# Two-layer graph network with attention: adjacency and weights laid out by the host instead of transposed on TensorE, adjacency loaded twice

## The chip, the core and the metric

One core of one Trainium2 chip runs the kernel. The metric is the device time of one launch in microseconds (us), the median of several runs. Rearranging the inputs and the result on the host happens outside that time, in this kernel and in the changed one.

## The reference, cut to what matters

64 independent graphs, each with 128 nodes and 256 features per node. `x` is 64x128x256, `adj` is 64x128x128, all float32.

```python
H  = (adj != 0)                        # incidence, per graph 128x128
w  = adj[:, 0, :]                      # first row of each adjacency
Dn = 1/(H @ w);  Be = 1/H.sum(axis=1)
def conv(x, W, b):                     # hypergraph convolution
    return Dn * (H @ (Be * (H.T @ (x @ W.T)))) + b
h  = layer_norm(relu(conv(x, W1, b1))) * gamma + beta      # 512 features
x1 = layer_norm(x + conv(h, W2, b2) + x)                   # 256 features
q, k, v = x1 @ Wq.T + bq, x1 @ Wk.T + bk, x1 @ Wv.T + bv
p  = adj * exp(q @ k.T);  p = p / p.sum(axis=2)
out = layer_norm(x1 + p @ v)
```

The adjacency is used twice: its non-zero pattern and first row build the node matrix at the start of a graph, its values weigh the attention at the end.

## The kernel before

The graphs are worked in 32 pairs (`G = 2`). Most buffers between stages exist once; `x_in`, `adj_in`, `adjT`, `s_mat`, `dn` and `resid` are rings of four pairs (`RING = 4`). There is no automatic scheduler: every engine has its own hand-written program with semaphore waits, and its `iteration(p)` works on several pairs at once, each at another stage. Pair p enters in iteration p, its second convolution runs in iteration p+2, its attention scores in iteration p+3, the weighing and the attention product in iteration p+4, its store in iteration p+5. So pairs 1 to 31 enter in iterations 1 to 31 (pair 0 ahead of them), and iterations 32 to 36 only drain.

The matrices are multiplied in two ways. Those with weights split both operands into a high and a low part of type float32r and make three passes (`three_passes`, lines 298 to 301). The others, among them the node-matrix products (L373, L382, L403), scores (L455) and attention (L465), are plain float32 and appear as two instructions each. Transposes go through TensorE with the identity `ident` and appear as one each.

TensorE's order in an iteration (lines 468 to 483) is:

```python
sh(p.back(2), 1); sh(p.back(2), 0)      # L403, h times node matrix
x1_transposed(p.back(3))                # L422
attention(p.back(4))                    # L465
adj_transposed(p)                       # L363
out2(p.back(2), 1)                      # three passes, w2g, sh
out1(p.back(1), 1); out1(p.back(1), 0)  # three passes, w1T, sx
out2(p.back(2), 0); node_matrix(p)      # L373
z_transposed(p.back(3)); values(p.back(3))
sx(p, 0); sx(p, 1); scores(p.back(3))   # L382, L455
```

`adj_transposed` (L358 to L364) transposes the two adjacencies of a pair into PSUM bank `b_first`. ScalarE copies them to the SBUF ring `adjT` (`copy_adjT`, L547 to L553). VectorE's `incidence` (L742 to L755) reads `adjT` and makes the 0/1 matrix `hT`, the counts and their reciprocals `be` (L753, L755). GpSimd's `first_row` (L962) copies the first row and `edge_weights` (L969) scales `hT` to `hb`; `node_matrix` multiplies the two. GpSimd's `weigh` (L1038) multiplies `adjT` with the exponentials to `pT`, four iterations later.

The second convolution of a pair goes: TensorE `sh` (L403) into PSUM, ScalarE `split_sh` (L586 to L591) writes the high part `sh_hi`, VectorE `split_sh` (L823 to L828) the low part `sh_lo`, and TensorE `out2` (L407) needs both. ScalarE's order after `copy_values` (L617 to L623, waits for TensorE's `values`) is `normalise_h` twice (L583), `exponential` (L631), `split_sx` (L569), `split_sh` of graph 1 (L590), `normalise_y`, `split_sh` of graph 0, `copy_adjT`. VectorE does `split_sx` (L804) and then `split_sh` of graph 1 (L827), `attention`, `incidence`. GpSimd does `weigh`, `first_row`, `beta_term_biased` (L999), `residual` (L1008), `edge_weights`.

All loads and stores of the loop are issued by the SyncE queue (L252 to L276): adjacency two pairs ahead, store five behind, `x` one ahead. With the natural layouts an adjacency transfer has pieces of 512 bytes, one of `x` pieces of 1 KB.

The opening (L279 to L291 for the loads, L486 to L509 for TensorE) transposes W1 (8 transposes, L308), W2 (8, L316) and Wv (4, L354) through PSUM. Its order on TensorE is adjacency 0, W1, node matrix 0, W2, `sx` 0, `beta_w2` (L321 to L327, 8 instructions with the whole of `w2T`), iteration 1, `m_transposed` (L329, Wq times Wk), `bias_products`, Wv, iteration 2. ScalarE copies the transposed W2 to `w2T` and splits W1 and Wv from PSUM.

## Time and profile before

| | us |
|---|---|
| runs: lowest, median, highest of 3 | 490.18, 492.51, 492.52 |
| span of the profiled execution, first to last instruction | 488.5 |
| around that span, if the profiled execution took the median | 4.0 |
| TensorE matmul busy in the span | 465.7 (95%) |
| VectorE, ScalarE, GpSimd busy | 388.6, 289.9, 288.8 |
| bytes moved, mean rate | 23.71 MB, 49 GB/s |

The profile's times count from the first instruction. It gives the span of the profiled execution; what the launch adds around it is taken as the difference to the median. Matmuls are pipelined: the duration printed for one is its latency through the array, and consecutive ones start closer together than that. What one costs the engine is the distance between starts.

### The profile page before, as it was taken

What the parts mean: (1) busy time and instruction counts of PE and PEld (TensorE: products, weight loads), DVE (VectorE), ACT (ScalarE), POOL (GpSimd) and SP (SyncE); (2) the same over time, 40 slices, a digit from 0 to 9 for tenths busy, and PEclk for the clock granted to TensorE, in tenths of its full rate; (3) what the DMA queues carried; (4) which work ended last, traced back from release to release, by engine and by line L of the source; (5) the groups of instructions that cost most, each with busy time, mean ns of one, the idle gap of its engine ahead of it and who ended that gap; (6) DMA issues with size and microseconds to landing.
All of it is one profiled execution on the core that took longest, in us unless ns stands there. A gap on an engine that the chain in (4) does not pass through costs nothing.

```text
span 488.5 us, 11844 instructions
## 1 busy us (share of the span) xinstructions
PE 465.7 (95%) x3448; PEld 438.7 (90%) x3448; DVE 388.6 (80%) x1294; ACT 289.9 (59%) x618; POOL 288.8 (59%) x428
## 2 busy tenths in 40 slices
PE   5979999999999999999999999999999999999971
PEld 5769999999999999999999999999999999999870
DVE  3587888888888888888888888888888888887742
ACT  3445566765566667655665765556667655666642
POOL 2245565567566655666665567666655666676532
PEclk9999999999999999999999999999999999999995
DMA  7311011101112110111111101111110111100001
GB/s 231 114 33 34 3 54 55 36 22 54 56 56 56 54 54 17 36 54 54 54 54 54 30 24 54 54 54 54 54 54 22 31 55 45 45 23 23 23 22 44
DMA packets 29311, 23.71 MB, mean 49 GB/s; under 512 B 2784, under 2 KB 28896, under 8 KB 29280
## 3 DMA queue, kind: packets, MB, share of 16 engines
q1 hardware_dynamic: 28160, 23.34, 15.6%
q8 instruction: 14, 0.23, 0.2%
q10 hardware_dynamic: 1056, 0.00, 0.1%
q0 software_dynamic: 64, 0.00, 0.1%
q14 instruction: 17, 0.14, 0.1%
HBM read 14.95 MB, written 8.39 MB: 48 GB/s over the span
## 4 chain that ended last, share of the span: by engine, by line
PE 89%; DVE 1%; issue 1%; ACT 1%; POOL 0%; ACTq 0%; POOLq 0%; DVEq 0%
PE bank L299 18%; PE bank L300 18%; PE bank L301 18%; PE bank L403 12%; PE bank L465 6%; PE bank L455 5%; PE bank L382 5%; PE bank L422 3%; PE bank L373 3%; PE bank L363 1%; ACT h_norm L583 0%; DVE y_pre L871 0%; POOL ln_rstd L981 0%; DVE ln_stats L779 0%; ACT val L622 0%
## 5 line engine op out<-in xcount | busy, mean ns | idle before, releaser
L981 POOL TENSOR_TENSOR ln_rstd<-ln_ve,neg_half 128x2 f32<-128x2 f32 x96 | 70.0, 729 | 93.7 <-DVE ln_ve L797 93.7
L576 ACT ACTIVATE h_relu<-h_pre 128x512 f32<-128x512 f32 x64 | 40.5, 632 | 103.8 <-DVE h_pre L812 103.6
L299 PE MATMUL bank<-w2g_hi,sh_hi 128*128 128x256 f32 x256 | 74.7, 292 | 0.8 <-DVE sh_lo L827 0.7
L301 PE MATMUL bank<-w2g_hi,sh_lo 128*128 128x256 f32 x256 | 72.2, 282 | 0.0
L300 PE MATMUL bank<-w2g_lo,sh_hi 128*128 128x256 f32 x256 | 72.1, 281 | 0.0
L403 PE MATMUL bank<-s_mat,h_norm 128*128 128x128 f32 x512 | 63.1, 276 | 3.2 <-ACT h_norm L583 3.2
L403 PEld LDWEIGHTS bank<-s_mat,h_norm 128*128 128x128 f32 x512 | 59.7, 192 | 3.8 <-issue 2.9
L583 ACT ACTIVATE h_norm<-h_relu,ln_shift,ln_rstd 128x512 f32<-128x512 f32 x64 | 48.5, 810 | 6.7 <-DVE ln_shift L820 6.7
L966 POOL TENSOR_TENSOR hb<-adjT,zero_row 128x2 f32<-128x2 f32 x32 | 6.5, 202 | 75.7 <-ACT adjT L552 75.7
L299 PEld LDWEIGHTS bank<-w2g_hi,sh_hi 128*128 128x128 f32 x256 | 48.2, 188 | 3.0 <-issue 1.7
L299 PE MATMUL bank<-w1T_hi,sx_hi 128*128 128x512 f32 x128 | 50.9, 397 | 0.0
L300 PE MATMUL bank<-w1T_lo,sx_hi 128*128 128x512 f32 x128 | 50.7, 396 | 0.0
L301 PE MATMUL bank<-w1T_hi,sx_lo 128*128 128x512 f32 x128 | 50.6, 395 | 0.0
L300 PEld LDWEIGHTS bank<-w2g_lo,sh_hi 128*128 128x128 f32 x256 | 48.3, 189 | 1.3
L812 DVE SCALAR_TENSOR_TENSOR h_pre<-bank,dn,b_rows 128x512 f32<-128x512 f32 x64 | 47.6, 745 | 1.1 <-PE bank L301 1.1
L301 PEld LDWEIGHTS bank<-w2g_hi,sh_lo 128*128 128x128 f32 x256 | 48.2, 188 | 0.0
L613 ACT ACTIVATE zT<-bank,small 128x256 f32<-128x256 f32 x64 | 26.9, 472 | 33.5 <-PE bank L301 33.5
L827 DVE TENSOR_TENSOR sh_lo<-bank,sh_hi 128x512 fp32r<-128x512 f32 x64 | 43.8, 684 | 1.4 <-ACT sh_hi L590 1.4
L1008 POOL TENSOR_TENSOR resid<-x_in,beta_term 128x512 f32<-128x512 f32 x32 | 41.6, 1299 | 5.3 <-POOL beta_term L999 4.7
L779 DVE BATCH_NORM_STATS2 ln_stats<-h_relu 128x6 f32<-128x512 f32 x64 | 43.8, 684 | 0.5 <-ACT h_relu L576 0.4
L1035 POOL TENSOR_TENSOR x_bv<-x,bv_rows 128x512 f32<-128x512 f32 x32 | 41.3, 1289 | 3.1 <-DVE y_pre L871 3.1
L999 POOL TENSOR_TENSOR beta_term<-beta_term,b_half 128x512 f32<-128x512 f32 x32 | 41.4, 1294 | 0.0
(107 smaller groups left out, 1339.9 us busy)
## 6 DMA issues: line engine op xcount, KB each, us to landing
x_in<-in_x_dram SPq DMA_DIRECT2D x32, 256.0 KB, 2.9
out_dram<-y SPq DMA_DIRECT2D x32, 256.0 KB, 2.2
adj_in<-in_adj_dram SPq DMA_DIRECT2D x32, 128.0 KB, 2.6
w_nat<-in_L_gnn_W_dram SPq DMA_DIRECT2D x2, 512.0 KB, 5.1
b_rows<-in_L_gnn_b_dram SPq DMA_DIRECT2D x1, 256.0 KB, 7.7
wq_nat<-in_L_gnn_Wq_w_dram SPq DMA_DIRECT2D x1, 256.0 KB, 6.8
wk_nat<-in_L_gnn_Wk_w_dram SPq DMA_DIRECT2D x1, 256.0 KB, 8.1
wv_nat<-in_L_gnn_Wv_w_dram SPq DMA_DIRECT2D x1, 256.0 KB, 6.9
```

Source lines behind the costliest of these rows:

```text
L299: pe.matmul(psum, hi, r_hi, start=start, stop=False)
L300: pe.matmul(psum, hi, r_lo, start=False, stop=False)
L301: return pe.matmul(psum, lo, r_hi, start=False, stop=stop)
L403: last = pe.matmul(b_conv2[g][:, hc * C:(hc + 1) * C], h_norm[:, g, hc * P:(hc + 1) * P], s_mat[:, p.slot, g, 0:C], start=True, stop=True)
L583: act.activation(h_norm[:, g, :], h_relu[:, g, :], ACT.Identity, scale=ln1_rstd[:, g:g + 1], bias=ln1_shift[:, g:g + 1]).then_inc(h_ready[ ...
L779: dve.bn_stats(stats[:, g, :], src[:, g, :]).then_inc(stats_done[g], 1)
L812: dve.scalar_tensor_tensor(h_pre[:, g, :], b_out1[g][:, :], dn[:, p.slot, g:g + 1], b1_rows[:, :], ALU.mult, ALU.add).then_inc(pre1_done[g ...
L827: dve.tensor_tensor(sh_lo[:, g], b_conv2[g][:, :].rearrange("p (c n) -> p c n", c=HC), sh_hi[:, g].bitcast(F32), ALU.subtract).then_inc(sh ...
L981: pool.tensor_tensor(rstd[:, :], ve[:, :], neg_half[:, :], ALU.pow).then_inc(rstd_done, 1)
L999: pool.tensor_tensor(beta_term[:, :, :], beta_term[:, :, :], b2_half[:, :].unsqueeze(1).to_broadcast([P, G, D]), ALU.add).then_inc(beta_bi ...
L1008: pool.tensor_tensor(resid[:, p.slot], x_in[:, p.slot], beta_term[:, :, :], ALU.add).then_inc(resid_ready, 1)
L1035: pool.tensor_tensor(x1_bv[:, :, :], x1[:, :, :], bv_rows[:, :].unsqueeze(1).to_broadcast([P, G, D]), ALU.add).then_inc(x1_bv_ready, 1)
```

## The change

The host hands over the adjacency transposed and grouped by pairs, `x` and the result grouped by pairs, W1, W2 and Wv transposed, and the bias columns as columns. In the kernel:

- All transposes of adjacency (64), W1, W2 and Wv (20) leave TensorE, and with them ScalarE's `copy_adjT` (32), `copy_w2T` (2). `split_w1T` and `split_wvT` read SBUF instead of PSUM.
- `adj_in` now holds the transposed adjacency; `incidence` and `first_row` read it and wait for its transfer. The ring `adjT`, read by `weigh`, is filled by a second transfer of the same data (`load_adj_again`), issued three iterations ahead of its use, as a fourth transfer on SyncE's queue in each iteration.
- `load_adj` waits for the readers `first_row` and `incidence` of four pairs back instead of for the transposes. `node_matrix` takes over the wait for `sx_lo` from `adj_transposed`.
- In the opening, W2 and Wv are loaded by ScalarE's queue; `x` of pair 0 goes second on SyncE's queue, Wq and Wk move forward; TensorE starts with `beta_w2`, and `m_transposed` moves ahead of iteration 1. ScalarE's `split_mT` and `split_wvT` move forward, the latter ahead of `normalise_h` of pair 0. Nothing moves in VectorE's and GpSimd's programs.

```diff
             def load_adj(p):
-                wait(sp, adjT_done, p.back(RING).number + 1)
-                sp.dma_start(adj_in[:, p.slot],
-                             adj_pairs[bass.ds(p.number, 1)].squeeze(0)).then_inc(adj_landed[p.slot], 16)
+                wait(sp, w_ready, p.back(RING).number + 1)
+                for g in range(G):
+                    wait(sp, hT_ready[g], p.back(RING).number + 1)
+                sp.dma_start(adj_in[:, p.slot], adj[bass.ds(p.number, 1)].squeeze(0)).then_inc(adj_landed[p.slot], 16)
+
+            def load_adj_again(p):
+                wait(sp, pT_ready, p.back(RING).number + 1)
+                sp.dma_start(adjT[:, p.slot],
+                             adj[bass.ds(p.number, 1)].squeeze(0)).then_inc(adj_again_landed[p.slot], 16)
...
                     load_x(p.back(-X_AHEAD))
+                if p.back(1).exists():
+                    load_adj_again(p.back(1))
...
             load_adj(pair(0))
-            sp.dma_start(w1_nat[:, :, :], w1.rearrange("(c p) d -> p c d", p=P)).then_inc(w1_landed, 16)
-            sp.dma_start(w2_nat[:, :, :], w2.rearrange("(c p) d -> p c d", p=P)).then_inc(w2_landed, 16)
             load_x(pair(0))
+            sp.dma_start(w1T[:, :, :], w1).then_inc(w1_landed, 16)
             load_adj(pair(1))
+            sp.dma_start(wq_nat[:, :, :], wq_w).then_inc(wqk_landed, 16)
+            sp.dma_start(wk_nat[:, :, :], wk_w).then_inc(wqk_landed, 16)
             sp.dma_start(b1_rows[:, :], b1.partition_broadcast(P)).then_inc(b1_landed, 16)
...
             def beta_w2():
                 pe.wait_ge(beta_landed, 16)
-                pe.wait_ge(w2T_ready, 2)
+                pe.wait_ge(w2_landed, 16)
...
-                    wait(pe, adjT_copied, p.number + 1)
+                    wait(pe, sx_lo_ready, p.back(1).number + 1)
...
                 attention(p.back(4))
-                adj_transposed(p)
                 out2(p.back(2), 1)
...
-            pe.wait_ge(ident_ready, 1)
-            adj_transposed(pair(0))
-            w1_transposed()
+            beta_w2()
             pe.wait_ge(consts_set, 4)
             node_matrix(pair(0))
-            w2_transposed()
             sx(pair(0), 0)
             sx(pair(0), 1)
-            beta_w2()
+            m_transposed()
             pe.wait_ge(w1T_hi_ready, DC)
             pe.wait_ge(w1T_lo_ready, DC)
             iteration(pair(1))
-            m_transposed()
             bias_products()
-            wv_transposed()
...
+            act.dma_start(w2T[:, :, :], w2).then_inc(w2_landed, 16)
+            act.dma_start(wvT[:, :, :], wv_w).then_inc(wv_landed, 16)
...
                 split_sh(p.back(2), 0)
-                copy_adjT(p)
                 split_x1T(p.back(3))
...
-                    wait(dve, adjT_copied, p.number + 1)
-                    for g in range(G):
-                        dve.tensor_scalar(hT[:, g, :], adjT[:, p.slot, g, :], 0.0, None, ALU.not_equal, ALU.add,
+                    wait(dve, adj_landed[p.slot], p.lap * 16 + 16)
+                    for g in range(G):
+                        dve.tensor_scalar(hT[:, g, :], adj_in[:, p.slot, g, :], 0.0, None, ALU.not_equal, ALU.add,
...
-                    wait(pool, adjT_copied, p.number + 1)
-                    pool.tensor_tensor(hb[:, :, C:C + 1], adjT[:, p.slot, :, 0:1], zero_row[:, :].unsqueeze(2),
+                    wait(pool, adj_landed[p.slot], p.lap * 16 + 16)
+                    pool.tensor_tensor(hb[:, :, C:C + 1], adj_in[:, p.slot, :, 0:1], zero_row[:, :].unsqueeze(2),
...
                     wait(pool, exp_done, p.number + 1)
+                    wait(pool, adj_again_landed[p.slot], p.lap * 16 + 16)
                     pool.tensor_tensor(pT[:, :, :], adjT[:, p.slot], e_mat[:, :, :], ALU.mult).then_inc(pT_ready, 1)
```

## Rows read from the trace of the kernel before

**Rows 1.** Stretch view, 240 to 360 us; busy us of each engine, clock, DMA share, GB/s
```profile
240.00:360.00 120.00, 120.00 (x912) 114.38 (x911) 101.55 (x345) 75.61 (x163) 76.30 (x111) 1.00 0.14 44
```

**Rows 2.** Groups by line, the adjacency transposes on TensorE; busy us, mean ns, idle before
```profile
L363 PE MATMUL bank<-ident,adj_in 128*128 128x128 f32 x64 | 12.5, 278 | 3.2 <-DMA adj_in<-in_adj_dram 3.2
```

**Rows 3.** Timeline of TensorE in one loop iteration; start us, duration us, instruction
```profile
249.20 1.04 PE L465 MATMUL bank<-val,pT 128*128 128x258 f32 x4
250.07 0.38 PE L363 MATMUL bank<-ident,adj_in 128*128 128x128 f32 x2
...
250.41 0.28 PE L300 MATMUL bank<-w2g_lo,sh_hi 128*128 128x256 f32 x1
```

**Rows 4.** Timeline of ScalarE in the same iteration
```profile
245.45 0.66 ACT L622 ACTIVATE val<-bank 128x257 f32<-128x257 f32 x2 [0.60 <-PE bank L301]
246.00 1.51 ACT L583 ACTIVATE h_norm<-h_relu,ln_shift,ln_rstd 128x512 f32<-128x512 f32 x2
...
248.38 0.62 ACT L590 ACTIVATE sh_hi<-bank 128x512 fp32r<-128x512 f32 x1
```

**Rows 5.** Timeline of VectorE in the same iteration
```profile
248.65 0.69 DVE L804 TENSOR_TENSOR sx_lo<-bank,sx_hi 128x512 fp32r<-128x512 f32 x1 [0.60 <-ACT sx_hi L569]
249.25 0.68 DVE L827 TENSOR_TENSOR sh_lo<-bank,sh_hi 128x512 fp32r<-128x512 f32 x1
```

**Rows 6.** Timeline of all engines in iteration 32, which has no adjacency to transpose
```profile
445.68 1.29 POOL L999 TENSOR_TENSOR beta_term<-beta_term,b_half 128x512 f32<-128x512 f32 x1
...
446.02 1.04 PE L465 MATMUL bank<-val,pT 128*128 128x258 f32 x4
446.08 0.68 DVE L827 TENSOR_TENSOR sh_lo<-bank,sh_hi 128x512 fp32r<-128x512 f32 x1
...
447.10 0.28 PE L300 MATMUL bank<-w2g_lo,sh_hi 128*128 128x256 f32 x1
```

**Rows 7.** Timeline in iteration 2, where TensorE waits for the same low part
```profile
25.16 0.69 DVE L827 TENSOR_TENSOR sh_lo<-bank,sh_hi 128x512 fp32r<-128x512 f32 x1
...
26.00 0.36 PE L299 MATMUL bank<-w2g_hi,sh_hi 128*128 128x256 f32 x1 [0.22 <-DVE sh_lo L827]
...
26.19 0.28 PE L300 MATMUL bank<-w2g_lo,sh_hi 128*128 128x256 f32 x1
```

**Rows 8.** Timeline of TensorE in the opening
```profile
7.29 1.07 PE L373 MATMUL bank<-hb,hT 128*128 128x130 f32 x4
8.16 1.92 PE L316 MATMUL bank<-ident,w_nat 128*128 128x128 f32 x8
10.09 1.59 PE L382 MATMUL bank<-s_mat,x_in 128*128 128x128 f32 x8
11.51 1.89 PE L325 MATMUL bank<-w2T,beta_col 128*128 128x256 f32 x8
13.24 0.41 PE L363 MATMUL bank<-ident,adj_in 128*128 128x128 f32 x2
...
36.45 0.35 PE L403 MATMUL bank<-s_mat,h_norm 128*128 128x128 f32 x1 [2.54 <-ACT h_norm L583]
```

**Rows 9.** Timeline of VectorE in the opening
```profile
12.41 0.69 DVE L804 TENSOR_TENSOR sx_lo<-bank,sx_hi 128x512 fp32r<-128x512 f32 x1 [0.58 <-ACT sx_hi L569]
...
15.49 0.17 DVE L753 TENSOR_SCALAR be<-count 128x2 f32<-128x2 f32 x1
...
27.25 0.65 DVE L753 TENSOR_SCALAR be<-count 128x2 f32<-128x2 f32 x1
```

**Rows 10.** DMA issues; count, KB each, median us from issue to landing
```profile
w_nat<-in_L_gnn_W_dram SPq DMA_DIRECT2D x2, 512.0 KB, 5.1
wk_nat<-in_L_gnn_Wk_w_dram SPq DMA_DIRECT2D x1, 256.0 KB, 8.1
```

**Rows 11.** Timeline, last small issue ahead of the place of W2 on ScalarE's queue
```profile
1.30 0.53 ACTq L514 DMA_DIRECT2D beta_col<-in_L_gnn_beta_dram  x1
```

**Rows 12.** Stretch view of the first 16 us; busy us of each engine, clock, DMA share, GB/s
```profile
0.00:16.00 16.00, 11.11 (x51) 9.57 (x52) 6.98 (x25) 6.38 (x10) 3.77 (x15) 1.00 0.84 247
```

More of the change, by code:

```diff
@@ L348, in bias_products @@
                 last.then_inc(small_done, 1)
-            def wv_transposed():
-                pe.wait_ge(wv_landed, 16)
-                for dc in range(DC):
-                    for oc in range(DC):
-                        last = pe.transpose(b_val[1][:, dc * D + oc * P:dc * D + (oc + 1) * P],
-                                            wv_nat[:, oc, dc * P:(dc + 1) * P], ident[:, :])
-                last.then_inc(wvT_done, 1)
-            def adj_transposed(p):
-                if p.exists():
-                    wait(pe, adj_landed[p.slot], p.lap * 16 + 16)
-                    wait(pe, sx_lo_ready, p.back(1).number + 1)
-                    for g in range(G):
-                        last = pe.transpose(b_first[:, g * C:(g + 1) * C], adj_in[:, p.slot, g, :], ident[:, :])
-                    last.then_inc(adjT_done, 1)
             def node_matrix(p):
@@ L678, in _ @@
             split_sh(pair(0), 0)
-            copy_adjT(pair(2))
-            split_mT()
-            split_wvT()
             relu(pair(1), 1)
@@ L1091 @@
     r = _run(nc, [arrays], core_ids=[0])
-    return r.results[0]["out_dram"]
+    out = r.results[0]["out_dram"].transpose(0, 2, 1, 3)
+    return _np.ascontiguousarray(out).reshape(inputs["x"].shape)
```

107 lines of the change are left out of this document (41 added, 66 removed).

## The prediction

> **What bounds the kernel now.** I read the stretches first. From 240 to 360 us TensorE's matmuls are busy 120.00 of 120.00 us, while VectorE is at 101.55 and the transfers use 0.14 of the DMA engines [rows 1]. So in the loop TensorE sets the pace, and what leaves it is worth its issue time, as long as nothing else is then late. The second view is the group of the adjacency transposes: 64 of them, 12.5 us busy, 278 ns each [rows 2]. Neither figure is their cost. The timeline gives that: two transposes start at 250.07, attention's four instructions before them at 249.20, the second instruction of `out2` at 250.41 [rows 3]. Attention's four start 250.07 - 249.20 = 0.87 us ahead, 258 columns at two instructions each, 0.22 apart, so a 256-column instruction of the faster three-pass kind is about half of that, 0.12. The first `out2` instruction is then worth 250.29, and the two transposes took 250.29 - 250.07 = 0.22 us.
>
> The third reading is the one on which I lean: what does `out2` need, and when is it there? Its low part `sh_lo` ends at 249.25 + 0.68 = 249.93 [rows 5], 0.48 us ahead of the second `out2` instruction [rows 3]. Where TensorE visibly waited for this tile, in iteration 2, `sh_lo` ended at 25.85 and the second instruction started at 26.19, 0.34 us behind [rows 7]. So 0.34 is the shortest distance seen and the slack in the loop is 0.48 - 0.34 = 0.14 us. That is less than the 0.22 us that leave ahead of it.
>
> Can `sh_lo` come earlier in the changed kernel? It hangs on a chain that starts with TensorE's `values`: ScalarE copies the values at 245.45, normalises h twice from 246.00, does e_mat and sx_hi, and sh_hi from 248.38 to 249.00, with no idle time marked ahead of any but the first [rows 4]. VectorE makes sx_lo when sx_hi is there, waiting 0.60 us for it, and sh_lo right behind it [rows 5]. None of these is removed or shortened. The removed `copy_adjT` stands behind them in ScalarE's order. TensorE's work from `values` to `out2` shrinks by 0.22 us, this chain doesn't.
>
> **The loop, part by part.** The kernel before holds the experiment already: iteration 32 has no adjacency to transpose. There attention starts at 446.02 and the second `out2` instruction at 447.10, 1.08 us later [rows 6], against 250.41 - 249.20 = 1.21 us in an ordinary iteration [rows 3]. `sh_lo` ends at 446.76, 0.34 us before 447.10: the same shortest distance as in iteration 2 [rows 7]. So an iteration without transposes gains 0.13 us, not 0.22. I take 0.13; bounds are 0.13 and 0.22, and zero if the chain gets longer by 0.13. Iterations 3 to 31 are 29, so the loop gives 29 x 0.13 = 3.8 us (6.4 at the upper bound). Iterations 1 and 2 belong to the opening, iterations 32 to 36 stay as they are.
>
> ScalarE's `copy_adjT` is off the path: ScalarE is at 75.6 of 120 us [rows 1], and its removal brings forward only x1T_hi, behind the chain. `incidence` and `first_row` lose a wait. For GpSimd this moves beta_term from behind the copied adjacency to right behind pT, about 2 us earlier, over VectorE's sx_lo and sh_lo. Iteration 32 has this too: beta_term at 445.68 for 1.29 us beside sh_lo at 446.08, which took 0.68 [rows 6], as in an ordinary iteration [rows 5]. I cost it at nothing. The operand hb of the node matrix only gets earlier by it; TensorE never waited for it in that stretch [rows 1].
>
> The second adjacency transfer is 32 x 128 KB, 4.2 MB. At a DMA share of 0.14 with 44 GB/s [rows 1] it adds 4.2 MB in 488.5 us, 9 GB/s, or 0.03 of share. SyncE's queue issues a fourth transfer per iteration; an issue of this kind took 0.53 us [rows 11], and an iteration is some 14 us (the span holds about 35). The transfer is issued three iterations before `weigh` reads it, and its slot was freed by `weigh` of four pairs back. `load_adj` waits for readers that finished two iterations ago. Behind a late one stand the store and the next x, each with an iteration or more to spare. Cost nothing; if such cover were gone, a wait would be up to the 5.1 us of a transfer in the crowded opening [rows 10].
>
> **The opening.** Before, the path goes: W1 transposes, node matrix 7.29, W2 transposes 8.16, sx 10.09, `beta_w2` 11.51 to 13.24, iteration 1 [rows 8]; sx_lo starts at 12.41 [rows 9]. From there VectorE carries the path through `incidence`, h_pre and the statistics until TensorE, after 2.54 us of idling, starts `sh` of pair 1 at 36.45 [rows 8]. That idle time says that TensorE work removed behind sx_lo (`m_transposed`, Wv's transposes) gains nothing there. What counts is when sx_lo starts. Now TensorE does `beta_w2` first and can't do anything before W2 has landed, not even the node matrix. W2 is the third transfer of ScalarE's queue, issued when the second is through, at 1.30 + 0.53 = 1.8 [rows 11]. The two 512 KB weights took 5.1 us from issue to landing [rows 10]: landed at 6.9. `beta_w2` took 1.73 us at 11.51, when the clock had risen. Ahead of that the same kind of instruction goes at half the pace: W2's eight transposes took 10.09 - 8.16 = 1.93 us, 0.24 each [rows 8], two in the loop 0.22, 0.11 each [rows 3]. So 3.4 us at the lower of the two levels, done at 10.3. Node matrix, copy and first sx: about 1.7 us (1.07 for the node matrix [rows 8], 0.62 for a copy by ScalarE such as sh_hi [rows 4]), sx starts at 12.0. From sx to sx_lo it was 12.41 - 10.09 = 2.3 us partly at the lower level, I take 2.0: sx_lo at 14.0, 1.6 us late. In its turn `be` in iteration 2 took 0.65 us beside GpSimd's beta_term, and 0.17 alone [rows 9]; beta_term will be over by then, which gives back 0.5. The opening loses 1.1 us. Bounds: W2 landing a microsecond sooner, at 5.9, a loss of 0.1; W2 taking the 8.1 us of Wk [rows 10], landing at 9.9, a loss of 4.1. I stay with the nearest row, a transfer of the same size in the same crowd.
>
> **Sum.** 488.5 - 3.8 + 1.1 = 485.8 us of span. The median of the runs is 492.5, 4.0 above the profiled span, and I leave that difference alone: 489.8 us. About 0.5% (2.5 us) is what a measurement of this kernel can tell from no change, so the forecast is just beyond it.
>
> **Rivals.**
> B, the whole 0.22 us: sh_lo gets earlier with the rest, or 0.34 isn't the minimum. For it: TensorE is full and ScalarE has room [rows 1]. Against it: iteration 32. It gives 492.5 - 6.4 + 1.1 = 487.2.
>
> C, slower: W2 last. If ScalarE's transfer is served behind what SyncE has queued, it lands when the opening's loads end. They keep 0.84 of the DMA engines busy for 16 us [rows 12], so at about 14.5; the opening then loses 1.1 + 7.6 = 8.7 us and the result is 492.5 - 3.8 + 8.7 = 497.4. From a landing at 9.6 on the loop's gain is used up; from 12.1 on the kernel is measurably slower. For it: the waiting instruction is TensorE's first and all stands behind it. Against: the first weights took 5.1 us from the same engines.
>
> D, the lock: GpSimd's beta_term, moved over sh_lo, holds it back. `be` at 0.65 instead of 0.17 shows that such a thing happens here [rows 9]. If sh_lo waited for the end of the 1.29 us beta_term it would be some 0.9 us late in each iteration, 29 x 0.8 = 23 us: about 513. Against it: 0.68 in iteration 32. The Trainium skill, SBUF — State Buffer, section "SBUF: two separate sides", has a rule for this: VectorE and GpSimd share one pair of ports under an exclusive lock held for the whole instruction, and a VectorE operation takes it in a two-port mode or with two inputs from SBUF. sh_lo reads one input from PSUM, so by that rule it goes free, and the trace agrees (0.68 us both times).
>
> E, nothing: the chain grows by a tenth of a microsecond in each iteration, or opening and loop cancel. 490.5 to 493.
>
> F, the printed duration is the cost: 64 x 278 ns [rows 2] = 17.8 us, 474.7. Against it: starts 0.11 us apart. The Trainium skill, TensorE: Matmul & The Clock Gate, section "Part 4: PE-mode transpose", gives about 275 ns for a transpose in a kernel's context, which by itself would give the same 17.6 us; the trace has that duration (272 to 278) but hides most of it behind the next instruction.
>
> **How the numbers follow.** Forecast 0.55, B 0.20, C and its milder forms 0.10, D 0.02, E 0.11, F 0.02. Within the forecast the opening's spread puts 0.33 beyond 0.5% and 0.22 within. Faster: 0.33 + 0.20 + 0.02 = 0.55. Same: 0.22 + 0.11 + 0.05 = 0.38. Slower: half of C and D, 0.07. The range reaches from B with a small opening loss (492.5 - 6.4 + 0.2 = 486.3) to the forecast with the opening's loss of 3.6 (492.3).
>
> **What would show it.** In the changed profile: L465 to the second `out2` instruction 1.08 us in every iteration, with sh_lo ending 0.34 before it, and a period shorter by 0.13 us. 0.99 us there is B; sh_lo longer than 0.7 is D. In the opening: `beta_w2` starting at about 7, sx_lo at 14, `sh` of pair 1 about 1.1 us later than 36.45. An empty TensorE until 10 or later is C. Wrong altogether: any new idle time of TensorE in the loop for adj_in, adjT or hb.

## The result, and the profile after

| | before | changed |
|---|---|---|
| median of 5 runs each, us | 491.06 | 494.83 |
| lowest, highest | 489.44, 492.52 | 494.53, 496.93 |
| ratio, with its 95% interval | | 1.0087 (1.0055 to 1.0119) |
| span of the profiled execution | 488.5 | 492.7 |
| mean granted clock in it | 0.990 | 0.983 |

The change makes the kernel 0.9% slower, where 0.5% faster was forecast. (Here and below the ratio is taken over all runs of both kernels; it is not the quotient of the two medians, which is 1.0077 here.) The spans differ by 4.2 us. To place them, take the start of the first regular attention (iteration 4), 28 iterations from there to the attention of iteration 32, and the rest:

| us | before | changed | difference |
|---|---|---|---|
| start to the attention of iteration 4 | 52.25 | 56.41 | +4.16 |
| 28 iterations | 393.77 | 394.03 | +0.26 |
| from there to the end | 42.5 | 42.3 | -0.2 |

So the opening lost the time, and the loop, which should have won 3.8 us, won nothing. **The loop first.** Timeline of one ordinary iteration of the changed kernel, TensorE and VectorE (start, duration, engine, line, instruction):

```profile
253.71 1.04 PE L433 MATMUL bank<-val,pT 128*128 128x258 f32 x4
254.59 0.36 PE L300 MATMUL bank<-w2g_hi,sh_hi 128*128 128x256 f32 x1
254.78 0.28 PE L301 MATMUL bank<-w2g_lo,sh_hi 128*128 128x256 f32 x1
...
255.97 0.28 PE L302 MATMUL bank<-w2g_hi,sh_lo 128*128 128x256 f32 x1
256.12 0.47 PE L300 MATMUL bank<-w1T_hi,sx_hi 128*128 128x512 f32 x1
256.43 0.39 PE L301 MATMUL bank<-w1T_lo,sx_hi 128*128 128x512 f32 x1
```
```profile
253.76 0.68 DVE L772 TENSOR_TENSOR sh_lo<-bank,sh_hi 128x512 fp32r<-128x512 f32 x1
254.78 0.23 DVE L811 RECIPROCAL den_rec<-bank 128x1 f32<-128x1 f32 x2 [0.34 <-PE bank L433]
255.10 0.88 DVE L816 SCALAR_TENSOR_TENSOR y_pre<-bank,den_rec,x_bv 128x256 f32<-128x256 f32 x2
```

Attention to the second `out2` instruction is 254.78 - 253.71 = 1.07 us, with `sh_lo` ending 0.34 ahead of it: what iteration 32 of the kernel before had announced [rows 6]. One step further on there is a second wait. The last `out2` instruction starts at 255.97, and the next work, `out1` of graph 1, could follow 0.12 later. It starts at 256.12, and its own second instruction comes 0.31 behind its first instead of 0.23. `out1` may not start before VectorE has read attention out of the bank: the two `y_pre` run from 255.10 to 255.98, and 0.14 us after their end `out1` goes. The first conv then needs 2.84 us (to 258.96) instead of 2.80. Iteration 32 of the kernel before had this wait too. Its timeline of VectorE and TensorE, with the start of `out1` in the ordinary iteration of [rows 3] ahead of it:

```profile
251.72 0.40 PE L299 MATMUL bank<-w1T_hi,sx_hi 128*128 128x512 f32 x1
...
447.10 0.23 DVE L866 RECIPROCAL den_rec<-bank 128x1 f32<-128x1 f32 x2 [0.34 <-PE bank L465]
447.41 0.88 DVE L871 SCALAR_TENSOR_TENSOR y_pre<-bank,den_rec,x_bv 128x256 f32<-128x256 f32 x2
...
448.43 0.47 PE L299 MATMUL bank<-w1T_hi,sx_hi 128*128 128x512 f32 x1
```

`y_pre` ends at 448.29, `out1` starts at 448.43, the same 0.14, and 2.41 us after attention's start at 446.02 [rows 6]. In an ordinary iteration of before that distance is 251.72 - 249.20 = 2.52. With the longer conv, an ordinary iteration went from 14.05 to 13.98 or 14.00 us. Five iterations, one in each lap of the loop (which is unrolled by four), are longer than the others in both kernels: 14.12 to 14.18 before, 14.17, 14.58, 14.34, 14.37 and 14.30 now. One more, at 126.57, has a late sx_lo and takes 14.30, and one takes 14.11. Together these use up what the ordinary ones gain.

The stretch that answers to [rows 1] shows why the busy shares don't tell this: TensorE's matmuls are as busy as before, although the window holds 912 - 881 = 31 fewer (17 or so are the transposes of its 8 to 9 pairs, the rest is where the window cuts): that share is full in both kernels and can't show a wait of a tenth of a microsecond. ScalarE lost 4 us of 120. The transfers grew from 44 to 59 GB/s in this window and from 49 to 57 over the span, where 9 more were forecast. Columns as in [rows 1]; under it the issues of the weights and of the two adjacency loads, which answer to [rows 10] (KB, median us to landing):

```profile
240.00:360.00 120.00, 120.00 (x881) 111.84 (x880) 100.13 (x339) 71.51 (x152) 76.41 (x110) 1.00 0.18 59
```
```profile
adj_in<-in_adj_dram SPq DMA_DIRECT2D x32, 128.0 KB, 2.7
adjT<-in_adj_dram SPq DMA_DIRECT2D x32, 128.0 KB, 2.5
w1T<-in_L_gnn_W_dram SPq DMA_DIRECT2D x1, 512.0 KB, 5.6
w2T<-in_L_gnn_W_dram ACTq DMA_DIRECT2D x1, 512.0 KB, 6.0
```

**The opening.** Timeline of TensorE, then of VectorE and GpSimd, in the changed kernel; behind them, of the kernel before, `sh` of pair 0 and its normalise_x1 in iteration 3:

```profile
7.83 3.73 PE L309 MATMUL bank<-w2T,beta_col 128*128 128x256 f32 x8 [7.83 <-DMA w2T<-in_L_gnn_W_dram]
11.37 0.63 PE L341 MATMUL bank<-hb,hT 128*128 128x130 f32 x4
12.48 1.16 PE L350 MATMUL bank<-s_mat,x_in 128*128 128x128 f32 x8 [0.48 <-ACT s_mat L511]
...
25.32 3.53 PE L371 MATMUL bank<-s_mat,h_norm 128*128 128x128 f32 x16 [2.15 <-ACT h_norm L533]
...
39.15 1.41 PE L371 MATMUL bank<-s_mat,h_norm 128*128 128x128 f32 x5 [2.33 <-ACT h_norm L533]
```
```profile
14.37 0.69 DVE L749 TENSOR_TENSOR sx_lo<-bank,sx_hi 128x512 fp32r<-128x512 f32 x1 [1.34 <-ACT sx_hi L519]
...
39.14 2.91 DVE L789 TENSOR_SCALAR x<-u,ln_mv,ln_rstd 128x256 f32<-128x256 f32 x2 [0.34 <-POOL ln_rstd L925]
...
39.21 1.28 POOL L943 TENSOR_TENSOR beta_term<-beta_term,b_half 128x512 f32<-128x512 f32 x1
40.63 1.27 POOL L952 TENSOR_TENSOR resid<-x_in,beta_term 128x512 f32<-128x512 f32 x1
```
```profile
23.36 2.02 PE L403 MATMUL bank<-s_mat,h_norm 128*128 128x128 f32 x16
36.43 0.74 DVE L844 TENSOR_SCALAR x<-u,ln_mv,ln_rstd 128x256 f32<-128x256 f32 x2 [0.34 <-POOL ln_rstd L981]
```

The stretch view of the changed kernel (busy us of PE, PEld, DVE, ACT, POOL with counts, granted clock, DMA share, GB/s):

```profile
24.00:28.00 4.00, 2.68 (x12) 2.71 (x13) 0.85 (x2) 2.60 (x4) 2.72 (x4) 0.63 0.04 5
36.00:40.00 4.00, 1.67 (x12) 1.51 (x11) 2.81 (x13) 1.91 (x3) 2.29 (x4) 0.84 0.00 0
40.00:44.00 4.00, 3.65 (x23) 3.44 (x23) 3.86 (x10) 1.77 (x4) 1.75 (x2) 0.73 0.27 66
```

Three steps add up to the 4.16 us.
- **W2.** TensorE waits for it until 7.83; `beta_w2`'s eight instructions take 11.37 - 7.83 = 3.5 us at the pace of the lower of the clock's two levels, and sx_lo comes at 14.37 instead of 12.41 [rows 9]: +1.96. Experiment 11 shows the share of the pace in it, 1.7. From sx_lo to `sh` of pair 0 it is 10.95 us in both kernels. The granted clock of the profile reads 1.00 here, as in [rows 12]; it is the pace that tells the level (3.5 us for what took 1.73 before).
- **The first fall of the clock.** The granted clock falls twice to 0.50, 1.2 GHz, for 3.4 us at 25.1 and again at 38.7, each time inside an idle stretch of TensorE of over 2 us. The 16 `sh` instructions at 25.32 took 3.5 us; 16 of them take 1.95 to 2.02 at 2.4 GHz. From `sh` of pair 0 to `sh` of pair 1 it is 13.83 us, before it was 36.45 - 23.36 = 13.09: +0.74. The profiled execution of before had no such fall, though TensorE idled for 2.54 us there too [rows 8].
- **The lock, and the second fall.** From `sh` of pair 1 to the first regular attention: 17.26 us instead of 15.80, +1.46. `normalise_x1` (L789) takes 2.91 us for two instructions that took 0.74 before, and all behind it on VectorE is late. It stands across GpSimd's beta_term and resid (39.21 to 41.90). The second fall of the clock, 38.7 to 42.1, lies in the same stretch, and either of the two nearly fills it alone: with the lock and no fall it is 17.22 (experiment 6), with a fall of 3.4 us and no lock 16.88 (experiment 7), with neither 15.75 (experiment 13, the second kernel). So the 1.46 can't be put down to one of them. The Trainium skill, SBUF — State Buffer, section "SBUF: two separate sides", has it that VectorE in a two-port mode and GpSimd exclude each other for whole instructions, and that whichever starts first has the ports. L789 reads and writes SBUF, and its two instructions ended 0.15 us behind GpSimd's two, so the trace agrees on the exclusion; by the printed starts VectorE was ahead by 0.07 us (39.14 against 39.21) and was held all the same.

A reading aid for all times below: between executions of one and the same kernel the number of clock falls differs. Of the 68 executions of the kernel before that ran beside the experiments, 23 have a mean clock of 0.990 or 0.991 and spans of 487.6 to 489.1 us, 45 have 0.982 to 0.986 and spans of 489.1 to 491.3. The profiled one, at 0.990, is of the first kind; the changed kernel's five are all at 0.980 to 0.983. The two kinds have median times of 490.5 and 492.1, so some 1.6 us of the 4.2 between the profiled spans go with the falls, which the kernel before mostly has as well.

### The profile page after: what moved, and what is told of

It is laid out like the page before. It is cut to its first block, busy times and chain, and to the rows that moved or that the text cites. A ratio compares the mean times of both kernels' runs of the same rounds, so it can differ in the third digit from the quotient of the medians.

```text
span 492.7 us, 11659 instructions
## 1 busy us (share of the span) xinstructions
PE 464.0 (94%) x3364; PEld 431.9 (88%) x3364; DVE 382.4 (78%) x1294; ACT 277.9 (56%) x584; POOL 287.7 (58%) x428
## 2 busy tenths in 40 slices
DMA packets 19966, 27.90 MB, mean 57 GB/s; under 512 B 2528, under 2 KB 10976, under 8 KB 19936
## 4 chain that ended last, share of the span: by engine, by line
PE 86%; DVE 2%; issue 2%; ACT 1%; POOL 0%; ACTq 0%; DVEq 0%; POOLq 0%
PE bank L300 19%; PE bank L301 18%; PE bank L302 18%; PE bank L371 11%; PE bank L433 6%; PE bank L423 5%; PE bank L350 5%; PE bank L390 3%; PE bank L341 3%; DVE x L789 0%; POOL ln_rstd L925 0%; DVE y_pre L816 0%; DVE sh_lo L772 0%; ACT h_norm L533 0%; ACT val L572 0%
## 5 line engine op out<-in xcount | busy, mean ns | idle before, releaser
L371 PE MATMUL bank<-s_mat,h_norm 128*128 128x128 f32 x512 | 66.1, 284 | 5.1 <-ACT h_norm L533 5.1
L371 PEld LDWEIGHTS bank<-s_mat,h_norm 128*128 128x128 f32 x512 | 62.6, 200 | 6.2 <-issue 5.0
L300 PE MATMUL bank<-w1T_hi,sx_hi 128*128 128x512 f32 x128 | 52.1, 407 | 0.2 <-DVE y_pre L816 0.2
L540 ACT ACTIVATE sh_hi<-bank 128x512 fp32r<-128x512 f32 x64 | 39.1, 611 | 4.1 <-PE bank L371 3.9
L919 POOL TENSOR_TENSOR hb<-hT,be 128x256 f32<-128x256 f32 x32 | 19.6, 614 | 36.8 <-DVE be L700 36.8
```

Source lines behind the costliest of these rows:

```text
L300: pe.matmul(psum, hi, r_hi, start=start, stop=False)
L371: last = pe.matmul(b_conv2[g][:, hc * C:(hc + 1) * C], h_norm[:, g, hc * P:(hc + 1) * P], s_mat[:, p.slot, g, 0:C], start=True, stop=True)
```

## The experiments

They ran in four groups, each beside runs of the kernel before, to which the ratios are. The medians of the kernel before were 491.41 us (experiments 1, 2, 6, 7), 492.34 (4, 8, 9), 491.54 (3, 10, 14, the first of 13) and 491.94 (5, 11, 12, the second of 13).

**1. The removed transposes put back, as work of no use** (`filler`, two transposes of the identity into `b_first`, in their old place, for pairs from 3 on):

```diff
                 attention(p.back(4))
+                filler(p)
                 out2(p.back(2), 1)
```


> The changed kernel with two transposes of the identity put back where the adjacency transposes were, from pair 3 on, with nothing that uses them; all else as changed. Theory: in the loop their place was only partly on the path (out2 waits for sh_lo, then out1 for y_pre), so attention-to-attention returns to 14.05 us, the iterations in which a lap of the loop ends return from 14.3 to 14.16, and the time stays within 1 us of the changed kernel's 494.8. Rival (TensorE sets the pace, so each pair costs 0.13 to 0.22 us): 29 pairs, 3.8 to 6.4 us slower, 498.6 to 501.2.

495.45 us, ratio 1.0093 (1.0066 to 1.0120); the 28 iterations took 395.18 us instead of 394.03, an ordinary one 14.04 or 14.05. These 58 transposes, which wait for sx_lo as the old ones did, are worth 0.6 to 1.2 us here. The long iterations of the laps stay (14.21 to 14.57), where 14.16 was expected, so the missing transposes don't cause them.

**2. The second wait taken away: VectorE weighs graph 1, for which `out1` waits, first.**

```diff
-                    for g in range(G):
+                    for g in (1, 0):
                         wait(dve, den_ready[g], p.number + 1)
```


> The changed kernel, but VectorE writes y_pre of graph 1 ahead of graph 0, since out1 of graph 1 runs first and waits for it. Theory: the extra 0.08 us between the first two out1 instructions (0.31 instead of 0.23) is a wait for y_pre; it goes, and the iterations that end a lap, where VectorE's branch makes y_pre late by up to 0.4, lose less: loop 28 x 0.07 plus about 1, so 2.5 to 3.5 us less, about 491.8. Rival (the gap is TensorE's own, from changing operands or banks): no change, 494.8, gap still 0.31.

491.62 us, ratio 1.0013 (0.9995 to 1.0032): 3.2 us less than the changed kernel, as expected. 28 iterations: 391.09. That is 13.97 an iteration instead of 14.07; most ordinary ones take 13.83 to 13.92, with attention to the second `out2` still 1.08 and the first conv down to 2.75. So the wait for `y_pre` is what had eaten the loop's gain.

**3. The other wait alone: sh of graph 1 split ahead of sx, on ScalarE and VectorE.**

```diff
-                split_sx(p.back(1))
                 split_sh(p.back(2), 1)
+                split_sx(p.back(1))
```


> The changed kernel with only the sh-before-sx order, the attention of graph 0 still weighed first. Theory (two waits in a row on TensorE after the attention: for sh_lo of graph 1 and for the weighed attention of graph 1; shortening the first alone only lengthens the second): attention to the second out2 0.99 instead of 1.08, but out1 no sooner after the attention, an ordinary iteration of 13.92 to 14.0, 493.5 to 495. Rival (the gain of both orders over the one, 491.6 to 487.6, is this order's own): 490 to 491.5, an ordinary iteration of 13.88.

494.22 us, ratio 1.0055 (1.0034 to 1.0076). Attention to the second `out2` is 0.99 now, out of there to `out1` 1.42 instead of 1.33: 2.41 in both, and the iteration stays at 13.97 to 14.00. What the first wait gives, the second takes, as expected.

**4. Both orders, on the changed kernel and on the kernel before.** The edits of 2 and 3 together.

> The changed kernel with y_pre of graph 1 first and, on ScalarE and VectorE, sh_hi and sh_lo of graph 1 ahead of sx_hi and sx_lo. Theory: both waits of the loop go, out2 no longer waits for sh_lo and out1 not for y_pre; attention to attention 13.83 us (14.05 less the two transposes), 0.09 less than with y_pre first alone in ordinary iterations and 0.25 less where sx_lo came late: 489 us, 2.5 us below e4_y_order. Rival (the waits only move to sx_lo or to the late sh_hi): 491.6 as e4_y_order.

487.63 us, ratio 0.9921 (0.9898 to 0.9944), faster than both kernels and 1.4 us below the 489 that were expected; an ordinary iteration of 13.82, 28 of them 388.4.

> Control: the kernel before with the same two reorderings and nothing else. Theory: it had 0.14 us of slack ahead of out2 and none of the waits, so the reorderings give nothing: 491.4, within 0.3% of the kernel before. Rival (the reorderings are a gain of their own, and what e4_y_order won has nothing to do with the removed transposes): 2 to 3 us faster than the kernel before.

497.34 us, ratio 1.0120 (1.0081 to 1.0159), 5 us slower, which was not expected. Timelines of both, VectorE and TensorE around the attention, this kernel first:

```profile
253.77 0.69 DVE L827 TENSOR_TENSOR sh_lo<-bank,sh_hi 128x512 fp32r<-128x512 f32 x1 [0.78 <-ACT sh_hi L590]
254.37 0.68 DVE L804 TENSOR_TENSOR sx_lo<-bank,sx_hi 128x512 fp32r<-128x512 f32 x1
...
254.14 1.04 PE L465 MATMUL bank<-val,pT 128*128 128x258 f32 x4
255.20 0.41 PE L363 MATMUL bank<-ident,adj_in 128*128 128x128 f32 x2
255.37 0.36 PE L299 MATMUL bank<-w2g_hi,sh_hi 128*128 128x256 f32 x1
```
```profile
250.15 1.04 PE L433 MATMUL bank<-val,pT 128*128 128x258 f32 x4
250.83 0.47 PE L300 MATMUL bank<-w2g_hi,sh_hi 128*128 128x256 f32 x1
251.14 0.28 PE L301 MATMUL bank<-w2g_lo,sh_hi 128*128 128x256 f32 x1
```

In the kernel before, the adjacency transposes use the bank that sx_lo reads. With sh_lo first, sx_lo ends at 255.05, the transposes go at 255.20, and `out2`, whose operands have long been there, is queued behind them: 1.43 us from attention to its second instruction, against 0.99 without transposes. This is 0.44 us an iteration, and it is what the transposes really cost the kernel: they keep the better order away. The same two orders take 7.2 us off the changed kernel (8.5, if each is measured from its own runs of the kernel before) and put 5.0 on the one before.

**5. The kernel before with both orders, the transposes one step later.**

```diff
-                adj_transposed(p)
                 out2(p.back(2), 1)
+                adj_transposed(p)
```


> The kernel before with both orders (497.3), its adjacency transposes put behind the second out2 instead of ahead of it. Theory (there they stand in the queue until the later sx_lo is ready, 0.44 us an iteration between attention and out2, of which 0.22 is their own work): attention to out2 0.99 instead of 1.43, the transposes' own 0.22 between out2 and out1, an ordinary iteration of 14.0 to 14.1 instead of 14.25, 490 to 492.5 in all. Rival (they go on costing 0.4 wherever they stand, because of the bank that they share with sx): 14.25 and 497.

522.63 us, ratio 1.0636 (1.0615 to 1.0656). Both expectations missed. Attention to the second `out2` is 0.99 as the theory had it, but an iteration is 15.0 to 15.2. Timeline of ScalarE, VectorE, GpSimd and TensorE:

```profile
285.03 0.39 ACT L552 ACTIVATE adjT<-bank 128x256 f32<-128x256 f32 x1 [1.26 <-PE bank L363]
...
289.11 0.63 ACT L576 ACTIVATE h_relu<-h_pre 128x512 f32<-128x512 f32 x1 [3.21 <-DVE h_pre L812]
289.65 0.58 ACT L605 ACTIVATE x1T<-bank 128x512 f32<-128x512 f32 x1
...
285.45 0.29 DVE L749 TENSOR_SCALAR_CACHE_REDUCE hT<-adjT 128x128 f32<-128x128 f32 x1 [0.82 <-ACT adjT L552]
...
286.06 0.90 DVE L753 TENSOR_SCALAR be<-count 128x2 f32<-128x2 f32 x1
...
285.64 1.29 POOL L999 TENSOR_TENSOR beta_term<-beta_term,b_half 128x512 f32<-128x512 f32 x1
...
287.91 0.36 PE L299 MATMUL bank<-w2g_hi,sh_hi 128*128 128x256 f32 x1 [0.15 <-DVE sh_lo L827]
...
290.37 0.35 PE L299 MATMUL bank<-x1T_hi,mT_hi 128*128 128x256 f32 x1 [0.36 <-ACT x1T L605]
```

The delay goes through VectorE. ScalarE waits 1.26 us for the transposes, and VectorE's incidence 0.82 for ScalarE's copy. Then `be` (128x2, 0.17 alone, 0.45 in an ordinary iteration of before) falls on beta_term and takes 0.90. All behind it is late: sh_lo of graph 0, for which `out2` of graph 0 waits 0.15, and h_pre, for which ScalarE waits 3.21. ScalarE's copy x1T stands behind that, and `z_transposed` waits for it and starts 0.97 after the node matrix instead of 0.37. This is rival D's mechanism in every iteration, again on another instruction than sh_lo. Of the two places that were tried for the transposes in that order, the first costs less.

**6. The kernel before with only the adjacency part of the change** (host layout of adj, second load, no transposes; weights as before).

```diff
                 attention(p.back(4))
-                adj_transposed(p)
                 out2(p.back(2), 1)
...
-                copy_adjT(p)
...
+                if p.back(1).exists():
+                    load_adj_again(p.back(1))
```


> The kernel before with the adjacency part of the change alone: adjacency transposed by the host, loaded twice, no adjacency transposes and copies; weights, x, order of the opening as before. Theory: the loop gains nothing to speak of (attention-to-attention 13.98, laps 14.3), and the opening keeps its order, so within 1.5 us of the kernel before (490 to 492.5); the lock on normalise_x1 in iteration 3 may show here too and cost 1 us. Rival (the second adjacency load or the extra queue entry costs the loop): slower than before by 2 us or more with TensorE idle for pT or hb. Rival (the transposes were worth their issue time): 4 to 6 us faster than before.

491.70 us, ratio 1.0006 (0.9990 to 1.0022). The loop is the changed kernel's: 394.06 for 28 iterations, long ones of 14.17, 14.58, 14.35, 14.33 and 14.30. The opening isn't: first regular attention at 53.01. normalise_x1 takes 2.90 us, so the lock belongs to this part; the other 3.4 of the 4.16 us belong to the weights part and to the falls of the clock, of which this execution had none ahead of the loop (0.993).

```profile
35.78 2.90 DVE L832 TENSOR_SCALAR x<-u,ln_mv,ln_rstd 128x256 f32<-128x256 f32 x2 [0.34 <-POOL ln_rstd L969]
```

**7. The lock taken away: beta_term waits for normalise_x1 of the pair before.**

```diff
+                    if p.back(1).exists():
+                        wait(pool, x1_ready, p.back(1).number + 1)
                     wait(pool, beta_scaled, p.number + 1)
```


> The changed kernel, but GpSimd's beta_term_biased also waits until VectorE has normalised x1 of the pair before. Theory: in iteration 3 the two normalise_x1 instructions take 2.91 us instead of 0.74 because GpSimd's beta_term and resid run over them; with the wait they take 0.74, sx_lo and sh_lo come some 2 us earlier there, and 1.0 to 1.8 us go from the total (about 493.4); the loop is unchanged. Rival (TensorE is held in iteration 3 by its own low clock and h_norm, not by the lock): no change, 494.8.

494.21 us, ratio 1.0061 (1.0042 to 1.0081), 0.6 us less, where 1.0 to 1.8 were expected. normalise_x1 is back at 0.74, and from `sh` of pair 1 to the first regular attention it is 16.88 us instead of 17.26: this execution's clock was down for 3.4 us from 41.3 (and for 6.8 from 24.3), and the fall holds that stretch by itself. Two executions without a fall show the lock's price alone: 17.22 us in experiment 6 (with the lock) and 15.75 in the second kernel of experiment 13 (without). So the lock costs 1.5 us, once per launch, where the clock doesn't fall, and 0.4 where it does.

**8. `m_transposed` back behind iteration 1, with its splits.**

```diff
-            m_transposed()
...
             iteration(pair(1))
+            m_transposed()
             bias_products()
```


> The changed kernel with m_transposed back between iteration 1 and bias_products, and ScalarE's split_mT and split_wvT back behind split_sh of pair 0; beta_w2 still first. Theory: in the changed kernel TensorE's clock falls at 25 us because between sx of pair 1 and sh of pair 0 only the one-column bias products and 2.1 us of idling are left; with m_transposed there again TensorE stays busy, the clock stays at the upper level through 25 us, and about 1 us is gained (493.8; 492.5 if the second fall at 39 us goes as well). Rival (the clock follows the late start alone): falls unchanged, no gain. Rival (sx_lo and W2 are all of the loss): no gain.

494.98 us, ratio 1.0072 (1.0046 to 1.0097): no gain in the median, where 1 us was expected. The profiled execution, the shortest of the five (493.44, the others 494.78 to 496.31), does lack the first fall: TensorE idles 0.42 us ahead of `sh` of pair 0 instead of 2.15, `sh` of pair 1 follows 12.88 later instead of 13.83, and the fall at 38.5 remains. Its mean clock is 0.987, that of the others 0.983 or 0.984; so this order does not keep the first fall away each time, and whether it does so more often is open.

**9. W2's product behind sx of pair 0.**

```diff
-            beta_w2()
             pe.wait_ge(consts_set, 4)
             node_matrix(pair(0))
             sx(pair(0), 0)
             sx(pair(0), 1)
+            beta_w2()
```


> The changed kernel with beta_w2 moved behind sx of pair 0: node matrix and sx first, then beta_w2, m_transposed, iteration 1. Theory: the wait for W2 (7.83 us) and beta_w2 at the lower clock (3.5 us) no longer stand ahead of sx_lo, which starts at about 7.5 to 9 instead of 14.4; then beta_w2 and m_transposed bound the start of out1 at about 13 instead of 15.2. 1.5 to 2.5 us gained, 492.5 to 493.3, if clock and lock stay as they are. Rival (the opening is bound by transfers or VectorE further on): sh of pair 1 still at 39, no gain.

494.78 us, ratio 1.0051 (1.0020 to 1.0081): nothing in the time, where 1.5 to 2.5 us were expected. sx_lo is at 11.96 instead of 14.37, but W2's product then runs from 11.02, still partly at the lower clock, the Wk/Wq product from 13.97, and the first conv starts at 15.51, later than in the changed kernel (15.21). The profiled execution, one of the two longest (496.04), had two falls of 6.8 us besides.

**10. W2's product behind the first conv**, with both orders and the edit of 8; VectorE's `halve_beta_w2` moves back to match.

```diff
-            beta_w2()
...
-            m_transposed()
...
-            iteration(pair(1))
+            out1(pair(0), 1)
+            out1(pair(0), 0)
+            beta_w2()
+            node_matrix(pair(1))
+            sx(pair(1), 0)
+            sx(pair(1), 1)
+            m_transposed()
             bias_products()
```


> The changed kernel with both orders (487.6 before), and with TensorE's W2 and Wk/Wq products moved out of the way: the beta_w2 product behind the first conv of pair 0, the Wk/Wq product behind sx of pair 1. Theory (W2 is late and its product stands ahead of everything): sx_lo of pair 0 at 12.0 instead of 14.3, first conv at 12.9 instead of 15.1, sh of pair 0 at 23.0 to 23.5 instead of 25.2, first regular attention at 53 to 54 instead of 55.7, loop unchanged at 388.4; 485.0 to 486.5. Rival (the opening is held by the falls of the clock and by the locked normalise_x1, and moves by what is put in front of it): first attention stays at 55 to 56 and the time at 487 to 488.

487.99 us, ratio 0.9935 (0.9913 to 0.9957), no better than 4 (487.63), where 485.0 to 486.5 was expected. The first conv starts 2.8 us sooner, and these are its instructions:

```profile
12.31 0.77 PE L300 MATMUL bank<-w1T_hi,sx_hi 128*128 128x512 f32 x1 [1.57 <-DVE sx_lo L753]
12.88 0.63 PE L301 MATMUL bank<-w1T_lo,sx_hi 128*128 128x512 f32 x1
13.30 0.63 PE L302 MATMUL bank<-w1T_hi,sx_lo 128*128 128x512 f32 x1
...
16.34 0.40 PE L301 MATMUL bank<-w1T_lo,sx_hi 128*128 128x512 f32 x1
16.58 0.40 PE L302 MATMUL bank<-w1T_hi,sx_lo 128*128 128x512 f32 x1
```

0.63 us and 0.43 apart, then 0.40 and 0.23 apart: until 15.9 TensorE runs at the pace of 1.2 GHz (the granted clock reads 1.00 here too). Without the weight transposes it had done only 12 instructions ahead of this conv, and had idled for 2.5 us between them and for 1.6 behind them. Hence a new theory: the transposes had also kept TensorE busy while the weights arrived, and the useful work met a clock that was up. It was tested by putting work of no use in their place.

**11. The changed kernel with 14 products of the identity with itself (`warm_up`), from 1.5 us on.**

```diff
+            pe.wait_ge(ident_ready, 1)
+            warm_up(14)
             beta_w2()
```


> The changed kernel with 14 products of the identity with itself, of no use, on TensorE from about 1.6 us until W2 has landed, in the place where the kernel before had its weight transposes. Theory (the opening is dearer since TensorE idles until 7.8 us and so meets its first work at half speed): the 8 products of beta_w2 take some 1.8 us instead of 3.5, sx_lo of pair 0 comes at 12.7 instead of 14.4, the first regular attention at 54.5 to 55.5 instead of 56.4, 492.8 to 494 instead of 494.8. Rival (the clock's start is not what makes the opening dearer): no change, 494.3 to 495.5, or more if the products make W2's wait longer.

493.29 us (492.47 to 493.50 in 10 runs), ratio 1.0032 (1.0019 to 1.0044): 1.5 less than the changed kernel (2.4, if each is measured from its own runs of the kernel before). Its TensorE:

```profile
1.54 4.90 PE L336 MATMUL bank<-ident 128*128 128x128 f32 x28 [1.54 <-POOL ident L903]
7.89 1.96 PE L309 MATMUL bank<-w2T,beta_col 128*128 128x256 f32 x8 [1.45 <-DMA w2T<-in_L_gnn_W_dram]
```

W2 lands no sooner, at 7.89, but its product takes 1.8 us instead of 3.5, sx_lo starts at 12.67 instead of 14.37, and `sh` of pair 0 1.7 us sooner. The first regular attention is at 55.35 instead of 56.41; in between this execution had a fall of 6.8 us where the changed kernel's had one of 3.4.

**12. The same in kernel 10** (8 products ahead of the node matrix, 6 behind it).

> The kernel with the filled opening and both orders (487.99), with 14 such products in two places: 8 ahead of the node matrix of pair 0, 6 between it and sx. Theory: the first conv of pair 0 runs at full speed from the start (12 products of 0.39 us, 2.7 us, instead of 4.5), sh of pair 0 begins at 23.5 instead of 25.3, first regular attention at 53.5 to 54.5 instead of 55.9; 485.5 to 487. Rival: 487.5 to 488.5, since what is won at the start is lost at the next stretch in which TensorE waits.

486.44 us, ratio 0.9884 (0.9860 to 0.9907), 1.5 us less than 10; the first conv at full speed from 11.58, first regular attention at 53.63 instead of 55.91. Time and first attention are as expected, so the products help in a second kernel too.

**13. The best of both: only the adjacency part, with the orders and the edit of 7; and that with 8 such products ahead of its transposes.**

> The kernel before with only the adjacency part of the change, and with three reorderings that cost no work: VectorE weighs the attention of graph 1 ahead of graph 0, ScalarE and VectorE split sh of graph 1 ahead of sx, and GpSimd leaves the biased beta term until normalise_x1 is through. Theory (the adjacency transposes are worth about 0.4 us an iteration once those orders are changed and nothing as long as they aren't; the weights part costs some 3 us in the opening): an ordinary iteration of 13.83 instead of 14.05, first regular attention at 52 to 53.5, 28 iterations in 388.5, span 483 to 485, 484.8 to 486.8 in all against 491.7 of the kernel before, and 1 to 3 below the variant with both orders on top of the whole change (487.6). Rival (the order only pays together with the other layouts of the weights, or the opening eats it again): 487.5 or more. Rival 2 (the two orders cost 5 us, as they did on top of the kernel before, 497.3): above 494.

486.00 us, ratio 0.9893 (0.9842 to 0.9944), as expected.

> The variant with only the adjacency part and the reorderings (486.0), with 8 such products ahead of its weight transposes. Theory: its transposes of W1 run at full speed and the chain to the first conv is 0.5 to 1 us shorter; 485.0 to 486.0. Rival: the weights arrive at 5.5 us whatever TensorE did before, and nothing moves: 485.7 to 486.5.

484.67 us, ratio 0.9871 (0.9831 to 0.9910), the lowest median of this study, though its interval overlaps that of the kernel without the products. Whether the useless products have a part in it is open: sx_lo (11.32 and 11.39) and `sh` of pair 0 (22.28 both) stand where they stood, the four executions run from 482.82 to 486.53 as the number of clock falls varies (0.993 to 0.982), and the two profiled executions differ in the falls.

**14. Kernel 10 with the edit of 7.**

> As the kernel with the filled opening, and GpSimd leaves the biased beta term until normalise_x1 is through. Theory: normalise_x1 of iteration 3 takes 0.74 us instead of 2.9, and sx_lo of that iteration comes 1.3 to 2 us sooner; of that at most 1 us reaches the first regular attention, since the variant with this alone gained nothing: within 1 us of the kernel without it. Rival (the lock is what holds iteration 3): 1.5 to 2 us less. Rival 2 (what GpSimd does later makes resid and the second conv late): more by 0.5 or over.

488.18 us, ratio 0.9928 (0.9907 to 0.9949), within 0.2 us of 10, as expected: normalise_x1 takes 0.73 us, but the attention of iteration 4 comes no sooner (56.75 and 55.91). From `sh` of pair 1 to there it is 16.87 and 16.86 us; both executions had a fall of the clock in it.

## Why the prediction was wrong

- **TensorE bounds the loop, its transposes cost 0.22 us of issue**: held.
- **The first wait, 0.13 us**: held to 0.01 us. sh_lo ends 0.34 us before the second `out2` instruction, 1.08 from attention.
- **"So an iteration without transposes gains 0.13 us", 29 x 0.13 = 3.8 us**: this is the step that failed. The distance to one instruction was taken for the length of the iteration. The kernel before held the answer in its iteration 32, which was read up to the second `out2` and not on to `out1`, 1.33 us later, where y_pre is waited for. That reading gives 2.52 - 2.41 = 0.11 less 0.04 for the longer conv, 0.07 an iteration. Measured: 0.05 to 0.07, and 28 iterations 0.26 us longer, since the lap ends and one late sx_lo add more. The term was 3.8 and is 0. Experiments 2 to 4 show the second wait as the cause.
- **The opening, a loss of 1.1 us**: mis-sized, it is 4.16 between the two profiled executions. W2 landed at 7.83, not 6.9; the pace at the lower clock (3.4 forecast, 3.5 measured) was right; sx_lo was to be at 14.0 and came at 14.37. `be` did get back to 0.17, but the 0.5 us that it was to give back isn't there: with `be` at 0.17 and no fall it is 13.00 us from `sh` of pair 0 to `sh` of pair 1 (experiment 6), against 13.09 before. Left out were the first fall of the clock (0.74) and the lock with the second fall (1.46). Of these the falls are not the change's alone, as most executions of the kernel before have them too; that the prediction rested on a profile without them was luck of the draw. What the removed transposes did for the clock was in the sum only as the half pace of W2's product; no term asked what keeping TensorE busy would save. Experiments 11 and 12 put that at 1.5 us.
- **Rival D, the lock**: thought out for sh_lo, with `be` seen as its victim, and given 0.02. Moving beta_term 2 us earlier over VectorE's queue did hit, not in each iteration but once, in iteration 3, and not sh_lo but normalise_x1. sh_lo went free (0.68), as its PSUM operand led one to think. What was missing was the list of every VectorE instruction that beta_term and resid now pass, with their durations.
- **Rival C, W2 last**: no. It landed where the two others of its size did, within a microsecond.
- **The second adjacency load**: cost nothing, as said. 27.90 MB at 57 GB/s, and no engine waits for adjT in the loop.
- **The sum** was made on 492.5, with 4.0 us around the span. But executions of the kernel before at the profiled one's mean clock, 0.990, took 489.65 to 491.94 us, so the span of 488.5 doesn't belong to 492.5. With the further runs the kernel before is at 491.06, and the profiled execution of the changed kernel has 1.8 around its span. On that base the same steps give 488.4, so the error is larger by 1.4 us than the distance to 489.8 shows.

What stays open: why the five lap ends cost more than before, 0.17 to 0.58 us over an ordinary iteration instead of 0.07 to 0.13. They come with the adjacency part (experiments 1 and 6). In four of the five, y_pre starts later behind den_rec (0.43 us instead of 0.31, once 0.67), in all five `sh` starts 0.07 to 0.15 later behind scores, and no record of the trace stands in between. Open too is why the clock falls in one execution and not in the next.

## What to carry to other kernels

An instruction that leaves an engine's queue is worth its issue time only up to the next wait, and then to the one after: read the iteration to its end, in the kernel's own iteration that lacks the work, if there is one. Work taken off TensorE at the start of a launch need not be time won: here what followed ran at the lower pace. Before a sum is made on one profile, see whether its execution is like the others: here it was of the kind without clock falls. And for a wait that is removed, write down which instructions of the neighbours the freed one now overlaps; the gain of such a change can lie in an order that it makes possible (here 7 us) and not in the work that it removes (here 0.6 to 1.2).

## What the runs showed of the hardware

- A TENSOR_SCALAR of VectorE from SBUF to SBUF (128x256) took 1.5 us instead of 0.4 beside a GpSimd TENSOR_TENSOR of 1.3 us, and a 128x2 one 0.90 (experiment 5) instead of 0.17; TENSOR_TENSOR with one input in PSUM kept its 0.68.
- In the loop of the changed kernel a three-pass product with 256 columns is followed after 0.12 us, one with 512 after 0.23; the first one behind a wait is followed only after 0.19 and 0.31. So a stall too short for the profile to mark as idle costs 0.07 to 0.08 beyond itself.
- The granted clock of TensorE fell in the opening of most profiled executions, for 3.4 or 6.8 us each time, in the changed kernel inside idle stretches of 2.2 and 2.3 us. In the kernel before, in experiment 6 and in the second kernel of 13 it did not fall there, with idle stretches of 2.4 and 2.5 us. In the first microseconds it reads 1.00 while the products go at half pace. The full pace came at 15.9 us with little work ahead of it (experiment 10); with 14 products of no use from 1.5 us on it was there at 7.9 (experiment 11).
